# A scan kernel on eight cores: copies of z, ytr, dt3 and turned C in other slots of the step

## The diff under test

The table gives z, y3, x3, c3, dt2, dt3, y0 and r0 other slots and another order of banks. The copy of ytr for block 0 moves from ScalarE's slot 13 to 12; VectorE's gate of block 3 (of the step before) moves from slot 8 to 12, that of block 0 from slot 15 to 18. No operation is added, removed or resized.

```diff
 SCHEDULE = {
-    "x0": (0, 1), "x1": (0, 4), "c0": (2, 4), "h1": (4, 4), "x2": (4, 5), "c1": (5, 7), "y3": (7, None),
-    "c2": (7, 9), "x3": (8, 9), "z0": (8, 10), "c3": (8, 11), "z1": (8, 12), "z2": (12, 13), "z3": (12, 13),
-    "xp": (13, 15), "y0": (13, None), "dt0": (14, 16), "dt1": (14, 16), "dt2": (17, 18), "dt3": (19, 19),
-    "r0": (20, 19), "out0": (20, 21), "t0": (21, 22), "t1": (23, 24), "y1": (24, None), "h22": (25, 25),
+    "x0": (0, 1), "x1": (0, 4), "c0": (2, 4), "h1": (4, 4), "x2": (4, 5), "c1": (5, 7), "c2": (7, 9),
+    "z0": (7, 9), "z1": (8, 10), "z2": (8, 10), "z3": (9, 11), "y3": (10, None), "x3": (10, 11), "c3": (11, 12),
+    "xp": (13, 15), "dt0": (14, 16), "dt1": (14, 16), "dt2": (16, 17), "dt3": (17, 18), "y0": (17, None),
+    "r0": (20, 20), "out0": (20, 21), "t0": (21, 22), "t1": (23, 24), "y1": (24, None), "h22": (25, 25),
     "h23": (25, 26), "h24": (26, 26), "f0": (26, 28), "f1": (28, 30), "y2": (30, None), "h28": (31, 31),
 }
...
 SILU_AT = 13
 
 SOFTPLUS_AT = 19
-TAKE_Y_AT = {4: 3, 13: 0, 20: 1, 29: 2}
-GATE_AT = {8: 3, 15: 0, 22: 1, 30: 2}
+TAKE_Y_AT = {4: 3, 12: 0, 20: 1, 29: 2}
+GATE_AT = {12: 3, 18: 0, 22: 1, 30: 2}
```

## The program it belongs to

```python
def _mamba(u, in_w, conv_w, conv_b, xp_w, dt_w, dt_b, A_log, Dp, out_w):
    xz = u @ in_w.T
    x, z = jnp.split(xz, 2, axis=-1)
    xpad = jnp.pad(x, ((0, 0), (D_CONV - 1, 0), (0, 0)))
    xc = conv_b + sum((xpad[:, k:k + L, :] * conv_w[:, k] for k in range(D_CONV)))
    x = jax.nn.silu(xc)
    xdbl = x @ xp_w.T
    dt = jax.nn.softplus(xdbl[..., :DT_RANK] @ dt_w.T + dt_b)
    Bm = xdbl[..., DT_RANK:DT_RANK + D_STATE]
    Cm = xdbl[..., DT_RANK + D_STATE:]
    A = -jnp.exp(A_log)
    dA = jnp.exp(dt[..., None] * A)
    dBx = (dt * x)[..., None] * Bm[:, :, None, :]
    def step(h, inp):
        a, bx, c = inp
        h = a * h + bx
        return (h, jnp.einsum('bdn,bn->bd', h, c))
    ...
    y = jnp.swapaxes(ys, 0, 1) + x * Dp
    y = y * jax.nn.silu(z)
    return y @ out_w.T
```

## The kernel as it stood

| what | value |
|---|---|
| time, median of 3 runs | 1367.35 us (1364.46 to 1377.39) |
| the profiled execution | 1368.31 us, span of its slowest core 1366.5 us |
| TensorE busy | 1089.1 us, 80% |
| VectorE busy | 1137.4 us, 83% |
| ScalarE busy | 1015.9 us, 74% |
| GpSimd busy | 1130.5 us, 83% |
| VectorE scans waiting for ScalarE's decays (into hs) | 81.0 us in 47 waits |
| spans of the cores | 1342.7 to 1366.5 us |
| mean granted TensorE clock, by core | 0.873 to 0.898 |

### One profiled run, no edit

One profiled execution on the slowest core, in us unless ns is written; L12 is line 12 of the kernel. 1 busy time (PEld: TensorE's weight loads), 2 busy tenths in 40 slices (PEclk: granted clock), 3 DMA queues, 4 the chain that ended last, 5 costly groups with the idle time before them and its releaser, 6 DMA issues.

```text
span 1366.5 us, 16215 instructions; the slowest of 8 cores (1342.7 to 1366.5 us)
## 1 busy us (share of the span) xinstructions
PE 1089.1 (80%) x4654; PEld 742.4 (54%) x4654; DVE 1137.4 (83%) x1769; ACT 1015.9 (74%) x2050; POOL 1130.5 (83%) x677
## 2 busy tenths in 40 slices
PE   4978777978786888788797878797978879888575
PEld 3734445555555655565555555565655555555453
DVE  2410689998999989898989899998989898989993
ACT  0022687887889787988978787979798887878670
POOL 0000789999999989999999999999999999999990
PEclk9777678989899979979798989898999999898778
DMA  7221608070414224060707052342507070604102
GB/s 222 95 106 67 168 2 168 1 173 5 124 53 101 77 43 135 15 163 3 175 0 152 26 119 72 68 124 46 144 21 170 0 184 1 167 5 119 53 12 92
DMA packets 74521, 118.61 MB, mean 87 GB/s; under 512 B 7104, under 2 KB 55360, under 8 KB 74048
## 3 DMA queue, kind: packets, MB, share of 16 engines
q1 hardware_dynamic: 73344, 114.37, 33.3%
q10 hardware_dynamic: 1088, 3.21, 0.9%
HBM read 107.65 MB, written 9.90 MB: 86 GB/s over the span
## 4 chain that ended last, share of the span: by engine, by line
ACT 21%; DVE 20%; PE 19%; POOL 17%; issue 14%; DMA 2%; SPq 0%; POOLq 0%; DVEq 0%; ACTq 0%
POOL dbx L1031 15%; DVE mamba_ps L960 9%; DVE hs L960 6%; ACT mamba_ps L800 6%; PE mamba_ps L569 5%; DVE hc L968 4%; ACT hc L780 4%; PE mamba_ps L702 3%; PE mamba_ps L556 3%; POOL hc L1039 2%; ACT hc L768 2%; PE mamba_ps L558 2%; ACT L851 1%; ACT L850 1%; ACT x L843 1%
## 5 line engine op out<-in xcount | busy, mean ns | idle before, releaser
L1031 POOL TENSOR_TENSOR dbx<-dtx,b_all 128x774 f32<-128x774 f32 x512 | 926.5, 1842 | 57.8 <-DVE hs L960 51.1
L960 DVE TENSOR_TENSOR_SCAN mamba_ps<-mamba_ps,dbx 128x387 f32<-128x387 f32 x768 | 690.3, 950 | 44.5 <-POOL dbx L1031 43.3
L800 ACT ACTIVATE mamba_ps<-dt,w 128x387 f32<-128x387 f32 x1024 | 559.0, 586 | 96.5 <-DVE hc L968 90.0
L702 PE MATMUL mamba_ps<-ident,hc 128*128 128x128 f32 x1728 | 269.6, 296 | 62.4 <-ACT ytr L863 39.7
L960 DVE TENSOR_TENSOR_SCAN hs<-mamba_ps,dbx 128x387 f32<-128x387 f32 x256 | 230.0, 945 | 81.1 <-ACT mamba_ps L800 81.0
L702 PEld LDWEIGHTS mamba_ps<-ident,hc 128*128 128x128 f32 x1728 | 219.4, 152 | 126.8 <-ACT ytr L863 48.4
L968 DVE TENSOR_TENSOR hc<-mamba_ps,c_all 128x256 f32<-128x256 f32 x608 | 223.7, 410 | 3.9 <-DMA c_all<-bc_scratch 3.9
L569 PE MATMUL mamba_ps<-x,taps 128*128 128x392 f32 (+3 forms) x512 | 183.4, 503 | 6.7 <-ACT x L817 6.7
L1039 POOL TENSOR_TENSOR hc<-hs,c_all 128x512 f32<-128x512 f32 x128 | 160.1, 1251 | 1.2 <-DMA c_all<-bc_scratch 1.2
L569 PEld LDWEIGHTS mamba_ps<-x,taps 128*128 128x128 f32 x512 | 97.5, 198 | 67.6 <-issue 13.4
L556 PE MATMUL mamba_ps<-u,w 128*128 128x392 f32 x256 | 105.4, 550 | 35.9 <-ACT x L817 31.0
(11 more groups left out here) (93 smaller groups left out, 1053.7 us busy)
## 6 DMA issues: line engine op xcount, KB each, us to landing
b_all<-bc_scratch SPq DMA_DIRECT2D x128, 392.0 KB, 6.0
c_all<-bc_scratch SPq DMA_DIRECT2D x128, 256.0 KB, 7.5
utok<-u_image SPq DMA_DIRECT2D x16, 392.0 KB
y_scratch<-ytok SPq DMA_DIRECT2D x16, 256.0 KB, 2.2
w<-in_w SPq DMA_DIRECT2D x2, 1932.0 KB, 13.2
u_image<-uo SPq DMA_DIRECT2D x7, 448.0 KB, 2.7
xb<-in_x ACTq DMA_DIRECT2D x2, 896.0 KB, 22.4
part<-u_image SPq DMA_DIRECT2D x1, 1792.0 KB, 9.0
```

The source lines that it names most:

```text
L702: ins = nc.tensor.matmul(y_ps[:, c * 128:(c + 1) * 128], hc[n % HC_RING][:, e * NEEDED + c * 128:e * NEEDED + (c + 1) * 128], ident[:, :], ...
L800: nc.scalar.activation(ps[:, state(n, e):state(n, e) + LIVE], blk(dt[t % 2], j)[:, 0:LIVE], ACT.Exp, scale=w[scan_of(t)][:, c:c + 1]).then ...
L960: nc.vector.tensor_tensor_scan(dst, h, dbx[n % BX_RING][:, e * T:e * T + LIVE], 0.0, ALU.mult, ALU.add).then_inc(scan_done, 1)
L1031: nc.gpsimd.tensor_tensor(view(dbx[n % BX_RING], 0, live), view(dtx, j * T, [[0, 2], [1, LIVE]]), view(b_all, 2 * g * T, live), ALU.mult). ...
```

## Forecast, written ahead of the run

VectorE (83% busy) was taken to set the pace, stopping at two table changes per step; 1.7 us lost less 1.0 gained is 0.7 us a step, about 10 us over 15 to 16 steps on 1367: 1376 us, range 1344 to 1394.

## On the chip

Run time went up by 3.1%.

| what | before | after |
|---|---|---|
| median, 4 runs each | 1369.92 us (1364.46 to 1377.39) | 1420.05 us (1406.39 to 1431.73) |
| ratio | 1 | 1.0314, 95% interval 1.0189 to 1.0438 |
| profiled execution | 1368.31 us, span 1366.5 | 1406.39 us, span 1404.6 |
| spans of the cores | 1342.7 to 1366.5 us | 1386.3 to 1404.6 us |
| mean granted TensorE clock, by core | 0.873 to 0.898 | 0.844 to 0.863 |

A forecast was written before the change was run, and what follows sets the result against it.

The forecast's parts named there:

- TensorE's list ends as late as before, so the Silu comes later: Stop behind the Silu: last product no earlier, 2.04 us of copies and decays behind it for 0.36, about 1.7 us later.
- The sum: Both table-change stops per step: 1.7 us lost at the Silu less 1.0 gained at the Softplus, 0.7 us more.
- the Softplus half gains 1.0 us a step in full: Stop behind the Softplus: copies of dt3 (0.48) and turned C (0.21) leave, block 0's gate (0.33) falls in; 1.0 of 1.17 us.
- The way to the other side: Silu stop: TensorE has hidden slack, c3 and ytr come in time; with the Softplus part 2.4 us a step gained, 1330 us.

## Looking back

### Why the prediction had the side right and the size wrong

**The main cause.** The kernel became 3.1% slower, some 43 us, where 0.6% was forecast (1420.05 us measured, 1376 forecast), because the change put work of ScalarE and VectorE that waits for TensorE's latest products ahead of their own urgent work, and took away the work (y0's products) that had filled the gap behind the small projection xp on TensorE, whose clock then ran at half (1.2 GHz) there in 72 of 120 steps (eight cores) against 5 of 120 before. ScalarE's copies and decays stand in one queue; a copy that waits holds up the decays behind it, and VectorE, which sets the pace, then stops. VectorE's stops around the two table changes grew from 71.7 to 110.3 us, and the span by 38.1. The change has two halves, and each was measured alone: the moves of z, y3, x3, c3 and ytr ahead of the Silu give +2.3%, those of dt2, dt3, y0 and turned C around the Softplus +1.2%.

**That TensorE's list ends as late as before, so the Silu comes later: right, and well sized for its own slots.** The forecast was 1.7 us a step; the stops at slots 12 to 14 grew by 24 us over 15 steps with this half alone, 1.6 a step. The sum counted what stands in ScalarE's queue behind the last product, and that was right too: with the copies of ytr and c3 put behind the decays of slot 13, the same counting gives 0.6 us a step, and these stops grew by 9.6 us, 0.64 a step. The prediction put all of it at the one stop behind the Silu; the trace has it as new stops at slots 12 and 13 (5.0 and 14.1 us), with slot 14 only from 50.3 to 55.6. What it left out is that ScalarE then also reaches the Softplus later: slot 20 grew from 21.4 to 29.3 us. The order in the queue is half of this: with those two copies behind the decays the loss fell from 2.3 to 1.1%. Moving only the copy of ytr cost nothing (ratio 1.0006), since its sum was nearly ready (a wait of 0.28 us in place of 2.36). And it isn't the chain from x3 to c3: with TensorE's order x3, c3 kept and only the z products and copies and ytr drawn ahead of the table change, the loss was still 1.8%, with the same stops.

The Trainium skill, "PSUM — Partial Sum Buffer", section "Engine vs sequencer instructions", says that the queues of ScalarE and VectorE are strictly first in, first out. The trace agrees: in no row shown does a decay overtake a copy that waits, and at 633.66 us the decays stand behind 2.36 us of waiting.

**That the Softplus half gains 1.0 us a step in full: this step failed.** The prediction said that ScalarE "had caught up with VectorE there, so this counts in full: 0.48 + 0.21 + 0.33 = 1.0 us gained": the copies of dt3 and turned C were to leave ScalarE's queue ahead of the stop at slot 20, and the gate of block 0 to fall into it. Alone, this half made the kernel 17 us slower, where 15 steps of that gain are 15 us faster. Two things were wrong.

The gain itself was over-sized. The Softplus reads dt of all four blocks, so dt3's copy (0.48) only moved from slot 19 to 18 and still stands ahead of the table load; and the gate (0.33) lies between the stops at slots 14 and 20 at its old slot 15 and at its new slot 18. Only turned C (0.21) left the queue. In the steps that kept the full clock the stop at slot 20 went from 1.2 to 0.8 us, a gain of 0.4 us.

And the sum had no term for TensorE's clock. With y0's products gone from behind xp, TensorE stood still for about 0.7 us ahead of the dt products, and dt2 or dt3 then ran at 0.50 of full clock in 72 of 120 steps (eight cores), against 5 of 120 before. In those 72 steps VectorE stopped 2.6 us at slots 15 to 18; in the 48 others 0.03 us, with the same tight order of dt2, dt3, y0 and the gate. So the low clock makes these stops, and the tight order alone does not; in the kernel before, the low clock cost about 3 us as well, at slot 20 (a stop of 4.2 us in its 5 steps, 1.2 in the others). With y0 and its gate put back, and the copies of dt2, dt3 and turned C left where the change has them, the low clock was in 1 of 120 steps, the stops at slots 15 to 18 were gone, and the loss of the whole change fell from 3.1 to 1.2%.

**The sum.** Forecast: 1.7 - 1.0 = 0.7 us a step. Measured on VectorE, over 15 steps: slots 12 to 14 +21.7, slots 15 to 18 +23.5, slot 20 -6.6, together 38.6 us or 2.6 a step. The Softplus term has the wrong sign: 16.9 us the wrong way where 15 the right way were forecast.

**The way to the other side** (TensorE has slack, 1330 us) didn't show: with the z copies early, TensorE stood still for only 0.19 and 0.46 us in the 20 us up to the end of its list, and ScalarE still waited for its last products.

### What to carry to other kernels

Before moving a copy earlier in an engine's queue, ask when its input is ready at the slower of the producer's speeds, and what stands behind it in the queue: here a copy that waited behind the pacing engine's input cost 1.1%, and ahead of it 2.3%. Before counting a moved operation as a gain at a stop, ask whether it really passes that stop: dt3's copy and the gate stayed on the same side of it. Work that fills a gap of TensorE between two dependent products (here y0 between xp and dt, 0.9 us) may be worth more than its own time, so look at the granted clock behind the gap before moving it. When two halves of a change can be built apart, time each: here one that was forecast as a gain was a third of the loss. And where only some steps of a run have an event, sort the steps by it: that told the cost of the low clock without another kernel.

### What the runs showed of the hardware

A gap of TensorE of some 0.7 us between dependent products went, in most steps, with a clock at half for the next products. Behind the wait for the Silu the clock is at half for some 3 us and more in most steps of every kernel. With y0 directly behind xp TensorE has no gap ahead of the dt products in nearly all steps, and the clock then stays at full over dt2 and dt3: no step of 120 had the low clock there in the Silu half, and 1 of 120 in the whole change with y0 put back. With y0 taken away there is a gap in every step (0.4 to 0.9 us in the whole change, mostly 0.74), and in most steps the clock is at 0.50 again from 7 to 9 us behind the start of xp, for some 10 us, with the gap ahead of xp at 2.79 us as well as at 3.64 us. With the gap ahead of xp at 3.64 us and y0 in place it isn't. So the longer wait isn't the trigger. The kernel before fits: TensorE had a gap of some 1.5 us there in 23 of 120 steps, and all 5 with the low clock are among them. The rule isn't clean: steps with the same gap kept the full clock (48 of 120 after the change), and what decides between them wasn't found.

The Trainium skill, "TensorE: Matmul & The Clock Gate", section "What's actually happening", says that a gate sets TensorE's clock to 1.2 or 2.4 GHz by how busy the engine has been recently. The trace agrees: most stretches behind the waits show 0.50 (0.52 over 717 to 723 us after the change) and the dense ones 1.00 (714 to 720 us before).

The stop of VectorE at slot 14, behind the Silu, was 3.7 us in each of 15 steps of the Silu half, whatever the stops at slots 12 and 13 were. In the kernel before it was 2.5 us in 8 steps, 4.0 in 6 and 5.1 in one, so the 2.52 us that the prediction read from one step was not the stop of every step.
